# Graph kernel on one core: the path stage in four groups of ten tiles instead of five groups, with the first edge rows loaded by SyncE and a new order of GpSimd's work

## The chip, the cores and the metric

The kernel runs on one core of a Trainium2 chip. The core has a matrix engine (TensorE, PE in the profile), VectorE (DVE), ScalarE (ACT), GpSimd (POOL) and SyncE (SP), and 16 DMA engines that the queues of SyncE and GpSimd share. The metric is the time on the device of one execution, in microseconds (us).

## The reference

There are 10,000 nodes with 512 values each and 5,000 edges, sorted by their target `dst`, each edge with 512 values of its own. A row of 512 is 16 segments of 32. Cut to what matters:

```python
def layer0(x, edges, coeff, src, dst, paths):          # 64 paths (i1, i2, i3)
    x1 = x[src].reshape(-1, 16, 32)
    x2 = edges.reshape(-1, 16, 32)
    contrib = coeff[None, :, None] * x1[:, i1, :] * x2[:, i2, :]
    edge_out = zeros(5000, 16, 32).at[:, i3, :].add(contrib)
    return zeros(10000, 512).at[dst].add(edge_out.reshape(-1, 512))

def layer1(x, src, dst, W, b, gamma, beta):
    agg = segment_sum(x[src], dst); h = where(indegree > 0, agg, x)
    h = relu(h @ W.T + b)
    return (h - mean(h, axis=0)) * rsqrt(var(h, axis=0) + 1e-5) * gamma + beta

x = layernorm(x + layer0(x, edge_attr, ...))
x = layernorm(x + layer1(x, ...))
```

## The kernel before

The kernel has four stages: the path stage (layer 0 on the edges), the node stage (first layer norm and the product with W), a second pass over the edges (layer 1's sums) and the output. The change is in the first.

**Tiles and groups.** The 5,000 edges lie in 40 tiles of 128 places, each tile sharing one place with the one before (127 new edges a tile). Tiles are taken in groups; `SIZES`, `STARTS` and `ENDS` give them: 5, 10, 10, 10 and 5 tiles. For a group the rows x[src] and the edge rows of all its tiles lie side by side in `x_src[k]` and `x_edge[k]`, the results in `msg[k]`, with k the group's number modulo 2.

**VectorE** runs over the 64 paths of a group: line 939 multiplies a segment of x by the coefficient and a segment of the edge rows, for all tiles of the group in one instruction; line 947 adds the product to a segment of `msg`. The segments come out of registers, so each pair has register instructions ahead of it. Ahead of a group VectorE waits for its loads (`group_loaded`) and for its zeroed messages (`group_zeroed`); behind it it raises `path_done` by the number of tiles. The first group's messages are zeroed by VectorE itself, at line 837.

**TensorE and ScalarE** then sum a group's tiles one after the other. Line 547 puts the tile's target rows x[dst], which GpSimd gathers into one of four buffers (`ring`), into a PSUM bank; line 537 multiplies the messages by a 128x128 matrix that says which places have the same target, and adds. A sum that goes on in the next tile is carried by ScalarE (line 691). ScalarE copies the finished tile out (lines 713 and 714) into one of two buffers, and SyncE stores it (line 296). These sums run beside VectorE's work on the next group; behind the last group they run alone.

**GpSimd** issues its work in one order, through `gather` (line 421): loads of groups 0 and 1, a memset of group 1's messages (line 441), row gathers of tiles 0 to 3, then the loop over groups. In it, it waits for `path_done` of group g, loads group g + 2 (two gathers a tile) with the row gathers of group g's tiles between (`row_tile`, which waits for the sum four tiles earlier), zeroes the messages (`zero_group`, which waits for all sums of group g) and sends a third of the row numbers (`send_rows`, line 446, one small scatter a tile, into a table of where each node's sum stands). When all are sent, the table is read back (line 477).

**SyncE** first loads the row numbers (lines 280 to 282), then W, dst broadcast to all partitions, the coefficients, the path indices and b (lines 284 to 288), then stores the sums. Before the last sums it stores the same-matrix (line 303).

The input is sorted, so the branches that sort it first (`flag > 0`) are not taken.

Of the kernel before, what the change touches and what calls it, by code (L numbers as in the profile page):

```python
# [39 lines left out]
P = 128  # L40
# [4 lines left out]
def build(nc, x, src, dst, edge_attr, coeffs, paths, W, b, gamma, beta, out):  # L45
    N, D = x.shape
    E = src.shape[0]
# [3 lines left out]
    EPT = P - 1  # L51
    ET = 40
    assert (ET - 1) * EPT < E <= ET * EPT and E % ET == 0
    QB = ET * P + 1
# [4 lines left out]
    GT = 10  # L59
    SIZES = (5, 10, 10, 10, 5)  # L60
    STARTS = (0, 5, 15, 25, 35)
    ENDS = (5, 15, 25, 35, 40)
    NG = len(SIZES)
    BATCH = 5
# [8 lines left out]
    with es:  # L73
# [12 lines left out]
        eid_q = dram("eid_q", (QB, 1), I32)  # L86
# [7 lines left out]
        def q_view(t, start, steps):  # L94
            return bass.AP(t.tensor, start, steps)
# [19 lines left out]
        place_b = arena[:, 0:QB - 1]  # L115
        less_b = arena[:, QB:2 * QB - 1]
        scr_b = arena[:, 2 * QB:3 * QB - 1]
        dst_at = coef_at + 5 * NPATH + 4
# [75 lines left out]
        def p_edge(j, h):  # L194
# [18 lines left out]
            "carry0", "rank_step", "row_numbers", "rows_ready", "cols_psum", "same16_step", "same16_ready",  # L213
            "acc_zeroed", "negb_ready", "rows_v", "table_sent", "reloaded", "table_float", "away_ready", "table_clear",
        )}
# [60 lines left out]
        def _(sp):  # L276

            sp.wait_ge(S["pads_ready"], 7)
            for k, q, w in ((0, dst, P + 1), (1, src, P)):
# [3 lines left out]
                             ).then_inc(S["first_rows"], 16)  # L283
            sp.dma_start(wload, W.rearrange("(c o) i -> o c i", o=P)).then_inc(S["w_loaded"], 16)
            sp.dma_start(dst_bi[:, 1:E + 1], q_view(dst, 0, [[0, P], [1, E]])).then_inc(S["dstb_loaded"], 16)
            sp.dma_start(coef, q_view(coeffs, 0, [[0, P], [1, NPATH]])).then_inc(S["small_loaded"], 16)
            sp.dma_start(path_i.rearrange("p w s -> p (w s)"), q_view(paths, 0, [[3 * NPATH, 1], [1, 3 * NPATH]])).then_inc(S["small_loaded"], 16)
            sp.dma_start(negb[:], q_view(b, 0, [[0, P], [1, D]])).then_inc(S["small_loaded"], 16)

            sp.wait_ge(S["row_numbers"], 2)  # L290
# [3 lines left out]
            def store_sum(t, k):  # L294
                sp.wait_ge(S["sum_out"], t + 1)
                sp.dma_start(drows(sum0, t, P), ring[:, 4 + k, :]).then_inc(sum0_stored[k], 16)

            with sp.Fori(0, STARTS[-1] // 2) as i:
                for k in range(2):
                    store_sum(2 * i + k, k)  # L300
            store_sum(ET - 6, 0)
            sp.wait_ge(S["same16_ready"], ET // BATCH)
            sp.dma_start(same_d, same16[:].rearrange("p t e -> p (t e)")).then_inc(S["same_saved"], 16)
            store_sum(ET - 5, 1)
            for n in range(4):
# [59 lines left out]
        def _(pool):  # L365
# [26 lines left out]
            with pool.If(flag > 0):  # L392
# [18 lines left out]
                pool.dma_start(dst_bi, q_view(dst_q, 0, [[0, P], [1, QB]])).then_inc(S["reloaded"], 16)  # L411
                pool.wait_ge(S["reloaded"], 16 * 4)
            pool.sem_inc(S["edges_final"], 1)
# [5 lines left out]
            def gather(dest, table, index, at, rows, done, **bounds):  # L419

                pool.indirect_dma_start(dest, None, table, bass.IndirectOffsetOnAxis(index[0:rows, at:at + 1], 0),  # L421
                                        **bounds).then_inc(done, 16)

            def load_tile(g, c):
                k = g % 2
                gather(x_src[k][:, c * D:(c + 1) * D], x, srcc, STARTS[g] + c, P, group_loaded[k])
                gather(x_edge[k][:, c * D:(c + 1) * D], edge_attr, eidc, STARTS[g] + c, P, group_loaded[k])

            def row_tile(t, base, table, index):

                if t >= 4 or base:
                    pool.wait_ge(S["sum_done"], 2 * (base + t - 3))
                gather(ring[:, t % 4, :], table, index, t, P, rows_loaded[t % 4])
# [25 lines left out]
            pool.wait_ge(S["row_numbers"], 2)  # L459
            pool.wait_ge(S["table_clear"], 16)  # L460
            for g in range(NG):
                if g + 2 < NG:
                    pool.wait_ge(S["path_done"], ENDS[g])
                    for c in range(SIZES[g + 2]):
                        load_tile(g + 2, c)
                        if 4 <= STARTS[g] + c < ENDS[g]:
                            row_tile(STARTS[g] + c, 0, x, dstc)
                    for t in range(max(4, STARTS[g] + SIZES[g + 2]), ENDS[g]):
                        row_tile(t, 0, x, dstc)
                    zero_group(g + 2)  # L470
                    send_rows(g * ET // 3, (g + 1) * ET // 3)
                else:
                    for t in range(STARTS[g], ENDS[g]):
                        row_tile(t, 0, x, dstc)
                if g == NG - 3:
                    pool.wait_ge(S["table_sent"], 16 * ET)
                    pool.dma_start(tab_i, q_view(tab_d, 0, [[P, NT], [1, P]])).then_inc(S["table_loaded"], 16)
# [349 lines left out]
        def _(dve):  # L827
# [98 lines left out]
            for g in range(NG):  # L926
                k = g % 2
                size = SIZES[g]
                dve.wait_ge(group_loaded[k], 2 * 16 * sum(SIZES[k:g + 1:2]))
                if g == 0:  # L930
# [204 lines left out]
```

## Time and profile before

| | us |
|---|---|
| median of 3 runs (915.17 to 925.83) | 916.79 |
| profiled execution | 916.84 |
| its span, first to last instruction | 915.0 |
| VectorE busy | 731.7 (80%) |
| TensorE busy | 631.2 (69%) |
| ScalarE busy | 429.0 (47%) |
| GpSimd busy | 383.4 (42%) |

The profiled execution took 916.84 us, of which its span is 915.0 us. Rows of a timeline read: start, duration, engine, line, operation, output and input, how many were merged, and in brackets how long the engine stood idle before and what released it. Register instructions do not count as busy; an engine's queue (DVEq, SPq) is its sequencer. The path stage with its last sums takes the first 324 us.

### The profile page before, as it was taken

To read this page: it belongs to the slowest core of one execution; us is meant where nothing else is said; L and a number is where in the kernel's file an instruction comes from. 1 tells how busy PE (TensorE), PEld (TensorE's weight loads), DVE (VectorE), ACT (ScalarE), POOL (GpSimd) and SP (SyncE) were. 2 spreads that over 40 slices of the span, in tenths; PEclk is the share of its full clock that TensorE was granted. 3 is DMA by queue.
4 is the path that set the end of the run, shared out by engine and by line. 5 is a ranking of instruction groups with operands and counts; after the bars stand their busy time and mean duration, and the time that the engine had idled before them with its cause. 6 is when DMAs were issued, how large, how long until landed. Compare 5 with 4: busy or idle time off the path is not lost.

```text
span 915.0 us, 14947 instructions
## 1 busy us (share of the span) xinstructions
PE 631.2 (69%) x2292; PEld 394.3 (43%) x2292; DVE 731.7 (80%) x1842; ACT 429.0 (47%) x976; POOL 383.4 (42%) x384
## 2 busy tenths in 40 slices
PE   0003203504526448899999898996999999999997
PEld 0002102303325336677777677773555423233332
DVE  3578999999977448999999889996777557677775
ACT  3002302321616246677667666774777234344444
POOL 4763856677563022223222222221555524444440
PEclk9999657966859679999999999998999989999999
DMA  6742706707417347667767766764889568888885
GB/s 237 210 119 84 215 1 192 246 23 212 135 49 236 132 154 234 228 240 245 243 238 245 235 221 232 245 216 160 253 270 284 169 218 262 267 275 279 275 278 189
DMA packets 96176, 188.69 MB, mean 206 GB/s; under 512 B 18026, under 2 KB 18232, under 8 KB 95742
## 3 DMA queue, kind: packets, MB, share of 16 engines
q1 hardware_dynamic: 69470, 130.01, 41.4%
q0 software_dynamic: 26656, 58.21, 22.0%
q14 instruction: 43, 0.35, 0.2%
q8 instruction: 7, 0.11, 0.1%
HBM read 129.16 MB, written 83.78 MB: 233 GB/s over the span
## 4 chain that ended last, share of the span: by engine, by line
PE 24%; DMA 20%; issue 20%; DVE 15%; DVEq 12%; ACT 5%; SPq 1%; POOL 1%; ACTq 1%; POOLq 0%
DVEq L939 8%; DMA ring<-sum,node_row 7%; DMA ring<-in_x 5%; DVE arena L939 5%; DMA ring<-z_d,cols_i 4%; DVEq L947 4%; DVE stat L972 3%; PE p_sum L668 3%; DVE acc L1030 3%; DVE arena L947 3%; DMA ring<-x_d 3%; PE p_sum L640 2%; PE p_t L668 2%; PE p_z L668 2%; ACT sq L776 2%
## 5 line engine op out<-in xcount | busy, mean ns | idle before, releaser
L939 DVE SCALAR_TENSOR_TENSOR arena<-arena 128x320 f32 (+1 forms) x320 | 153.8, 481 | 36.7 <-issue 14.2
L421 POOL DMA_INDIRECT ring<-sum,node_row x79 | 83.4, 1056 | 219.9 <-DMA ring<-in_x 197.2
L772 ACT ACTIVATE stdv<-mv,epsc 128x1 f32<-128x1 f32 (+1 forms) x158 | 46.5, 294 | 193.1 <-DVE mv L976 193.0
L947 DVE TENSOR_TENSOR arena<-arena 128x320 f32 (+1 forms) x320 | 133.6, 417 | 3.5 <-DVE arena L947 1.8
L588 PE MATMUL p_z<-W_hi,x_hi 128*128 128x512 f32 (+1 forms) x316 | 124.2, 393 | 0.0
L589 PE MATMUL p_z<-W_lo,x_hi 128*128 128x512 f32 (+1 forms) x316 | 124.2, 393 | 0.0
L421 POOL DMA_INDIRECT arena<-sum,node_row x79 | 78.7, 997 | 107.7 <-DVE arena L1094 88.3
L585 PE MATMUL p_z<-W_hi,x_lo 128*128 128x512 f32 (+1 forms) x316 | 92.8, 416 | 24.2 <-DVE x_lo L995 20.6
L547 PE MATMUL p_z<-ring,ident 128*128 128x256 f32 x80 | 25.4, 446 | 107.6 <-DMA ring<-in_x,cols_i 105.6
L547 PE MATMUL p_t<-ring,ident 128*128 128x256 f32 x80 | 27.4, 475 | 71.8 <-DMA ring<-in_x,cols_i 69.5
L585 PEld LDWEIGHTS p_z<-W_hi,x_lo 128*128 128x128 f32 (+1 forms) x316 | 53.4, 188 | 46.9 <-issue 39.5
L972 DVE BATCH_NORM_STATS2 stat<-ring 128x6 f32<-128x512 f32 (+1 forms) x79 | 54.3, 688 | 17.3 <-DMA ring<-sum,node_row 17.1
L547 PEld LDWEIGHTS p_z<-ring,ident 128*128 128x128 f32 x80 | 16.7, 221 | 114.0 <-issue 106.1
L588 PEld LDWEIGHTS p_z<-W_hi,x_hi 128*128 128x128 f32 (+1 forms) x316 | 59.5, 188 | 14.0
L589 PEld LDWEIGHTS p_z<-W_lo,x_hi 128*128 128x128 f32 (+1 forms) x316 | 59.4, 188 | 13.7
L755 ACT ACTIVATE ring<-ring,nmr,rstd 128x512 f32<-128x512 f32 (+1 forms) x79 | 64.9, 822 | 0.4 <-DVE nmr L985 0.4
L421 POOL DMA_INDIRECT ring<-z_d,cols_i x40 | 41.6, 1040 | 50.4 <-PE p_t L537 16.9
L421 POOL DMA_INDIRECT arena<-in_x,cols_i x40 | 40.1, 1002 | 50.7 <-DVEq L958 28.6
L1017 DVE TENSOR_TENSOR acc<-acc,sq 128x512 f32<-128x512 f32 (+1 forms) x79 | 54.6, 692 | 6.4 <-ACT sq L776 2.9
L1030 DVE SCALAR_TENSOR_TENSOR acc<-arena,noedge,acc 128x512 f32<-128x512 f32 (+1 forms) x79 | 58.8, 745 | 0.0
L776 ACT ACTIVATE sq<-arena,noedge 128x512 f32 (+2 forms) x79 | 57.2, 725 | 1.4 <-DVE arena L1006 1.4
L421 POOL DMA_INDIRECT ring<-in_x,cols_i x40 | 39.9, 998 | 41.4 <-PE p_z L537 26.3
(171 smaller groups left out, 1386.3 us busy)
## 6 DMA issues: line engine op xcount, KB each, us to landing
ring<-in_x SPq DMA_DIRECT2D x78, 256.0 KB, 2.7
x_d<-ring SPq DMA_DIRECT2D x78, 256.0 KB, 2.6
z_d<-arena SPq DMA_DIRECT2D x78, 256.0 KB, 2.0
ring<-x_d SPq DMA_DIRECT2D x78, 256.0 KB, 2.9
sum<-ring SPq DMA_DIRECT2D x60, 256.0 KB, 3.7
out<-xT SPq DMA_DIRECT2D x26, 256.0 KB, 2.7
out<-WT SPq DMA_DIRECT2D x26, 256.0 KB, 2.6
out<-acc SPq DMA_DIRECT2D x26, 256.0 KB, 2.6
```

The source lines that it names most:

```text
L421: pool.indirect_dma_start(dest, None, table, bass.IndirectOffsetOnAxis(index[0:rows, at:at + 1], 0), **bounds).then_inc(done, 16)
L547: pe.matmul(p_edge(j, h), ident0[:], ring[:, j % 4, halves[h]], start=True, stop=False)
L585: mm = pe.matmul(p_z[k][0:rows, :], x1_lo[:, c, 0:rows], W_hi[:, c, :], start=(c == 0), stop=False)
L588: pe.matmul(p_z[k][0:rows, :], x1_hi[:, k, c, 0:rows], W_hi[:, c, :], start=False, stop=False)
L589: mm = pe.matmul(p_z[k][0:rows, :], x1_hi[:, k, c, 0:rows], W_lo[:, c, :], start=False, stop=(c == KD - 1))
L668: pe.matmul(p_out[slot][0:rows, :], ident[0:rows, 0:rows], zcols(n)[0:rows], start=False, stop=True).then_inc(S["res_ready"], 1)
L755: act.activation(ring[0:rows, slot, :], ring[0:rows, slot, :], ACT.Identity, scale=col(rstd, slot)[0:rows], bias=col(nmr, slot)[0:rows]).t ...
L776: act.activation(sq[0:rows, par, :], rows_in, ACT.Square, scale=mask).then_inc(S["sq_ready"], 1)
L939: dve.scalar_tensor_tensor(prod[n % 4].rearrange("p (t s) -> p t s", s=EXT)[:, 0:size, :], part(x_src[k], src, size), coef[:, n:n + 1], pa ...
L947: dve.tensor_tensor(to, to, prod[n % 4].rearrange("p (t s) -> p t s", s=EXT)[:, 0:size, :], ALU.add).then_inc(S["path_step"], 1)
L972: dve.bn_stats(stat6[0:rows, slot % 2, :], rin).then_inc(S["stats6"], 1)
L1030: dve.scalar_tensor_tensor(acc[0:rows, 0, :], rows_in, mask, acc[0:rows, 0, :], ALU.mult, ALU.add).then_inc(S["acc_ready"], 1)
```

## The change

The groups become four of ten tiles. The edge rows of the first group are loaded by SyncE, as plain rows ahead of its other loads, and GpSimd gathers only x for that group. W and dst go behind the small loads. GpSimd sends the first 20 row numbers ahead of its loop and ten in each of the first two rounds, and gathers the row tile four ahead of the one that the loop stands at. The store of the same-matrix follows the new groups. (In the branch for unsorted input the first edge tiles are gathered again; it is not taken, and left out here with the scratch space that it needs.)

```diff
-    SIZES = (5, 10, 10, 10, 5)
-    STARTS = (0, 5, 15, 25, 35)
-    ENDS = (5, 15, 25, 35, 40)
+    SIZES = (10, 10, 10, 10)
+    STARTS = (0, 10, 20, 30)
+    ENDS = (10, 20, 30, 40)
...
-            sp.dma_start(wload, W.rearrange("(c o) i -> o c i", o=P)).then_inc(S["w_loaded"], 16)
-            sp.dma_start(dst_bi[:, 1:E + 1], q_view(dst, 0, [[0, P], [1, E]])).then_inc(S["dstb_loaded"], 16)
+            for t in range(SIZES[0]):
+                tile_rows = x_edge[0][:, t * D:(t + 1) * D]
+                if t:
+                    sp.dma_start(tile_rows, edge_attr[t * EPT - 1:t * EPT + EPT, :]).then_inc(S["first_edges"], 16)
+                else:
+                    sp.dma_start(tile_rows[0:1], edge_attr[0:1, :]).then_inc(S["first_edges"], 16)
+                    sp.dma_start(tile_rows[1:16], edge_attr[0:15, :]).then_inc(S["first_edges"], 16)
+                    sp.dma_start(tile_rows[16:P], edge_attr[15:EPT, :]).then_inc(S["first_edges"], 16)
             sp.dma_start(coef, q_view(coeffs, 0, [[0, P], [1, NPATH]])).then_inc(S["small_loaded"], 16)
...
             sp.dma_start(negb[:], q_view(b, 0, [[0, P], [1, D]])).then_inc(S["small_loaded"], 16)
+            sp.dma_start(wload, W.rearrange("(c o) i -> o c i", o=P)).then_inc(S["w_loaded"], 16)
+            sp.dma_start(dst_bi[:, 1:E + 1], q_view(dst, 0, [[0, P], [1, E]])).then_inc(S["dstb_loaded"], 16)
...
-            store_sum(ET - 6, 0)
             sp.wait_ge(S["same16_ready"], ET // BATCH)
             sp.dma_start(same_d, same16[:].rearrange("p t e -> p (t e)")).then_inc(S["same_saved"], 16)
-            store_sum(ET - 5, 1)
+            for t in range(STARTS[-1], ET - 4):
+                store_sum(t, t % 2)
...
                 gather(x_src[k][:, c * D:(c + 1) * D], x, srcc, STARTS[g] + c, P, group_loaded[k])
-                gather(x_edge[k][:, c * D:(c + 1) * D], edge_attr, eidc, STARTS[g] + c, P, group_loaded[k])
+                if g:
+                    gather(x_edge[k][:, c * D:(c + 1) * D], edge_attr, eidc, STARTS[g] + c, P, group_loaded[k])
...
+            send_rows(0, ET // 2)
             for g in range(NG):
                 if g + 2 < NG:
                     pool.wait_ge(S["path_done"], ENDS[g])
-                    for c in range(SIZES[g + 2]):
+                for c in range(SIZES[g]):
+                    if g + 2 < NG:
                         load_tile(g + 2, c)
-                        if 4 <= STARTS[g] + c < ENDS[g]:
-                            row_tile(STARTS[g] + c, 0, x, dstc)
-                    for t in range(max(4, STARTS[g] + SIZES[g + 2]), ENDS[g]):
-                        row_tile(t, 0, x, dstc)
+                    if STARTS[g] + c + 4 < ET:
+                        row_tile(STARTS[g] + c + 4, 0, x, dstc)
+                if g + 2 < NG:
                     zero_group(g + 2)
-                    send_rows(g * ET // 3, (g + 1) * ET // 3)
-                else:
-                    for t in range(STARTS[g], ENDS[g]):
-                        row_tile(t, 0, x, dstc)
+                    send_rows((g + 2) * ET // 4, (g + 3) * ET // 4)
...
-                dve.wait_ge(group_loaded[k], 2 * 16 * sum(SIZES[k:g + 1:2]))
+                dve.wait_ge(group_loaded[k], 16 * (2 * sum(SIZES[k:g + 1:2]) - (0 if k else SIZES[0])))
+                if g == 0:
+                    dve.wait_ge(S["first_edges"], 16 * (SIZES[0] + 2))
```

The line numbers of the changed kernel differ from those before: GpSimd's gathers are at line 436 instead of 421, its memset of messages at 457 instead of 441, its sends at 462 instead of 446.

The first place is SyncE's queue at the start, behind the loads of the row numbers. Before (`arena` is the large buffer that holds the groups, W and dst; `negb` is b; `tab_d` is the table):

```order
L284 DMA arena<-in_L_gnn_W 128x4x512
L285 DMA arena<-in_dst 128x5000
L286 DMA arena<-in_L_gnn_path_coeffs 128x64
L287 DMA arena<-in_L_gnn_path_indices 1x192
L288 DMA negb<-in_L_gnn_b 128x512
L291 DMA tab_d<-node_row 128x79
```

And now:

```order
L289 DMA arena<-in_edge_attr 1x512
L290 DMA arena<-in_edge_attr 15x512
L291 DMA arena<-in_edge_attr 112x512
L287 DMA arena<-in_edge_attr 128x512 x9
L292 DMA arena<-in_L_gnn_path_coeffs 128x64
L293 DMA arena<-in_L_gnn_path_indices 1x192
L294 DMA negb<-in_L_gnn_b 128x512
L295 DMA arena<-in_L_gnn_W 128x4x512
L296 DMA arena<-in_dst 128x5000
L299 DMA tab_d<-node_row 128x79
```

Twelve transfers of edge rows stand ahead of all else, and W and dst have moved behind the small loads.

The second place is GpSimd's queue from the memset of group 1's messages to the first loads of group 2 (`ring` takes the rows of a tile to be summed, `acc` is cleared for the node stage). Before:

```order
L441 MEMSET arena 128x5120
L421 DMA ring<-in_x,cols_i 128x512 x4
L457 MEMSET acc 128x512
L458 MEMSET acc 128x512
L421 DMA arena<-in_x,cols_i 128x512
L421 DMA arena<-in_edge_attr,cols_i 128x512
```

And now:

```order
L457 MEMSET arena 128x5120
L436 DMA ring<-in_x,cols_i 128x512 x4
L473 MEMSET acc 128x512
L474 MEMSET acc 128x512
L462 DMA tab_d<-row_ids,cols_i 10112x1 x20
L436 DMA arena<-in_x,cols_i 128x512
L436 DMA arena<-in_edge_attr,cols_i 128x512
L436 DMA ring<-in_x,cols_i 128x512
```

Twenty sends stand ahead of the first load of group 2, and a row gather stands behind the first pair of loads already.

The third place is the end of GpSimd's part in the path stage, from the last memset of messages on (`sq` takes the table). Before:

```order
L441 MEMSET arena 128x2560
L446 DMA tab_d<-row_ids,cols_i 10112x1 x14
L477 DMA sq<-tab_d 79x128
L421 DMA ring<-in_x,cols_i 128x512 x15
L421 DMA ring<-sum,node_row 128x512 x78
```

And now:

```order
L457 MEMSET arena 128x5120
L462 DMA tab_d<-row_ids,cols_i 10112x1 x10
L491 DMA sq<-tab_d 79x128
L436 DMA ring<-in_x,cols_i 128x512 x16
L436 DMA ring<-sum,node_row 128x512 x78
```

The last row gathers are those of tiles 24 to 39 where they were those of tiles 25 to 39, and they now stand in two rounds of the loop with no load between them.

## Rows read from the trace of the kernel before

**Rows 1.** The chain that ended last, 0 to 345 us, share by line

```profile
by line: issue 32.9%; DVEq L939 20.5%; DVE arena L939 12.2%; DVEq L947 9.5%; DVE arena L947 7.2%; POOL arena L421 2.5%; DMA ring<-sum,node_row 1.8%; DMA sum<-ring 1.6%; DMA arena<-in_edge_attr,cols_i 1.1%; DVEq L937 1.0%; PE p_z L537 0.8%; 
```

**Rows 2.** VectorE's timeline: first product of each group, and the last sum

```profile
30.09 0.87 DVE L939 SCALAR_TENSOR_TENSOR arena<-arena 128x160 f32 x2 [11.67 <-DMA arena<-in_edge_attr,cols_i]
...
82.08 1.04 DVE L939 SCALAR_TENSOR_TENSOR arena<-arena 128x320 f32 x2 [0.42 <-issue]
...
140.23 1.03 DVE L939 SCALAR_TENSOR_TENSOR arena<-arena 128x320 f32 x2 [0.69 <-DVE arena L947]
...
198.45 1.04 DVE L939 SCALAR_TENSOR_TENSOR arena<-arena 128x320 f32 x2 [0.70 <-DVE arena L947]
...
256.61 0.92 DVE L939 SCALAR_TENSOR_TENSOR arena<-arena 128x160 f32 x2 [0.68 <-DVE arena L947]
...
307.52 0.32 DVE L947 TENSOR_TENSOR arena<-arena 128x160 f32 x1 [0.29 <-DVE arena L947]
```

**Rows 3.** Groups of instructions by form, VectorE, 0 to 330 us: the products

```profile
L939 DVE SCALAR_TENSOR_TENSOR arena<-arena 128x320 f32 x192 | 104.6, 546 | 3.5 <-issue 2.1 <-DVE arena L947 1.4
...
L939 DVE SCALAR_TENSOR_TENSOR arena<-arena 128x160 f32 x128 | 49.2, 385 | 33.2 <-issue 12.2 <-DMA arena<-in_edge_attr,cols_i 11.7 <-DVE arena L947 0.7
```

**Rows 4.** Busy time by engine in one large group (columns PE, PEld, DVE, ACT, POOL)

```profile
198.40:256.60 58.20, 22.89 (x80) 17.52 (x80) 56.32 (x128) 19.48 (x66) 38.51 (x37) 0.71 0.46 137
```

**Rows 5.** GpSimd's timeline: first load of group 2, a memset, first and last send

```profile
81.91 0.95 POOL L421 DMA_INDIRECT arena<-in_x,cols_i  x1 [19.67 <-DVEq L958]
...
109.00 4.38 POOL L441 MEMSET arena<- 128x5120 f32 x1
113.56 1.15 POOL L446 DMA_INDIRECT tab_d<-row_ids,cols_i  x1 [0.18 <-issue]
...
129.96 0.98 POOL L446 DMA_INDIRECT tab_d<-row_ids,cols_i  x1 [0.30 <-issue]
```

**Rows 6.** Timeline of the head, 0 to 60 us

```profile
1.36 2.19 DVE L837 MEMSET arena<- 128x2560 f32 x1 [1.36 <-PEq L1124]
...
3.69 0.43 SPq L284 DMA_DIRECT2D arena<-in_L_gnn_W  x1
...
5.44 0.22 DVE L839 CAST ring<-sq 40x129 f32<-40x129 int32 x1 [1.89 <-DMA sq<-in_src]
...
14.03 1.16 POOL L421 DMA_INDIRECT arena<-in_x,cols_i  x1 [10.81 <-issue]
15.29 1.28 ACT L678 ACT_TABLE_LOAD   x1 [15.29 <-DMA arena<-in_dst]
...
25.52 0.95 POOL L421 DMA_INDIRECT arena<-in_edge_attr,cols_i  x1 [0.30 <-issue]
```

**Rows 7.** Windows of the head (columns as rows 4, then clock, DMA share, GB/s)

```profile
6.00:8.00 2.00, 0.19 (x2) 0.08 (x2) 0.42 (x2) 0.00 (x0) 0.00 (x0) 1.00 1.03 394
...
6.00:14.00 8.00, 1.04 (x8) 0.79 (x8) 3.05 (x17) 0.00 (x0) 0.00 (x0) 1.00 1.07 433
16.00:52.00 36.00, 0.00 (x0) 0.00 (x0) 19.17 (x64) 7.84 (x10) 27.47 (x30) 1.00 0.73 207
```

**Rows 8.** Timelines of ScalarE and GpSimd: copies of tiles 25 and 33, row gathers

```profile
273.01 0.36 ACT L713 COPY ring<-p_z 128x256 f32<-128x256 f32 x1
...
290.94 0.37 ACT L713 COPY ring<-p_z 128x256 f32<-128x256 f32 x1 [1.27 <-DMA sum<-ring]
...
285.88 1.09 POOL L421 DMA_INDIRECT ring<-in_x,cols_i  x1 [0.69 <-PE p_z L537]
287.61 1.02 POOL L421 DMA_INDIRECT ring<-in_x,cols_i  x1 [0.63 <-PE p_t L537]
...
146.27 1.02 POOL L421 DMA_INDIRECT ring<-in_x,cols_i  x1 [0.30 <-issue]
...
150.19 0.96 POOL L421 DMA_INDIRECT ring<-in_x,cols_i  x1 [0.31 <-PE p_z L537]
```

**Rows 9.** GpSimd's timeline: the first gather of the node stage

```profile
323.87 1.02 POOL L421 DMA_INDIRECT ring<-sum,node_row  x1 [12.17 <-DMA sum<-ring]
```

More of the change, by code:

```diff
@@ L115, in build @@
         place_b = arena[:, 0:QB - 1]
-        less_b = arena[:, QB:2 * QB - 1]
-        scr_b = arena[:, 2 * QB:3 * QB - 1]
+        less_b = arena[:, QB - 1:2 * (QB - 1)]
+        scr_b = arena[:, 3 * (QB - 1):4 * (QB - 1)]
         dst_at = coef_at + 5 * NPATH + 4
@@ L213, in build @@
             "carry0", "rank_step", "row_numbers", "rows_ready", "cols_psum", "same16_step", "same16_ready",
-            "acc_zeroed", "negb_ready", "rows_v", "table_sent", "reloaded", "table_float", "away_ready", "table_clear",
+            "acc_zeroed", "negb_ready", "rows_v", "table_sent", "reloaded", "table_float", "away_ready", "table_clear", "first_edges", "edges_again",
         )}
@@ L411, in _ @@
                 pool.dma_start(dst_bi, q_view(dst_q, 0, [[0, P], [1, QB]])).then_inc(S["reloaded"], 16)
-                pool.wait_ge(S["reloaded"], 16 * 4)
+                again = sort_i[:, 0, 0:SIZES[0]]
+                pool.dma_start(again, q_view(eid_q, 0, [[1, P], [EPT, SIZES[0]]]), allow_slow_non_contiguous=True).then_inc(S["reloaded"], 16)
+                pool.wait_ge(S["reloaded"], 16 * 5)
+                pool.wait_ge(S["first_edges"], 16 * (SIZES[0] + 2))
+                for t in range(SIZES[0]):
+                    pool.indirect_dma_start(x_edge[0][:, t * D:(t + 1) * D], None, edge_attr,
+                                            bass.IndirectOffsetOnAxis(again[:, t:t + 1], 0)).then_inc(S["edges_again"], 16)
+                pool.wait_ge(S["edges_again"], 16 * SIZES[0])
             pool.sem_inc(S["edges_final"], 1)
```

## The prediction

> **What bounds the kernel now.** I first read the chain of work that ended last, for the stretch up to the node stage (0 to 345 us). Nearly everything that carries a name there belongs to VectorE's path loop, lines 939 and 947, and the largest share, "issue", is time for which the profile shows no other wait [rows 1]. So the question is how long VectorE takes from the first product to the last sum of the path stage, and what stands ahead of and behind that.
>
> The timeline of VectorE gives the five groups by the start of their first product: 30.09, 82.08, 140.23, 198.45 and 256.61 us, and the last sum ends at 307.52 + 0.32 = 307.84 us [rows 2]. Ten tiles take 58.15, 58.22 and 58.16 us from start to start. Five tiles take 51.99 us (first group) and 51.23 us (last group, to its last sum). Half the columns cost 0.88 of the time. The groups of instructions say why: the product takes 385 ns on 160 columns and 546 ns on 320 [rows 3], yet 51.2 us over 64 paths is 0.80 us for a path in a small group and 58.2 us is 0.91 us in a large one: what the sequencer does for each pair is nearly the same for either width.
>
> The reader should also see that nobody makes VectorE wait between the groups. In a whole large group VectorE is busy 56.32 of 58.20 us, GpSimd 38.51 [rows 4], and GpSimd stood still for 19.67 us ahead of its first loads for group 2, released by VectorE's queue [rows 5].
>
> **The change, part by part.** The sum is made against the profiled execution, 916.84 us (its span of 915.0 us and 1.84 us around it). The median of the runs shown is 916.79, so the two agree.
>
> *Four groups for five.* Before, the path stage runs 307.84 - 30.09 = 277.75 us. After, it is three groups of 58.18 us (the mean above) from start to start and a last one to its last sum. The old fifth group's first product came 0.68 us after the sum before it [rows 2], so a last group counts 57.5 us. That makes 3 x 58.18 + 57.5 = 232.0 us, a gain of **45.7 us**.
>
> *The head.* The first group now needs ten gathers of x by GpSimd and ten edge tiles by SyncE, where before GpSimd alternated five and five: ten gathers either way. They start at 14.03, and the tenth was issued at 25.52 + 0.95 = 26.47 [rows 6]; the first product, released by it, came 3.6 us later [rows 2]. By issue alone the start stays at 30.1 us. Two things can push it. First, VectorE's memset of the first messages doubles: the old one is 2.19 us from 1.36 to 3.55, the new one ends near 5.74, while the row numbers land at 5.42 (their conversion began at 5.44) [rows 6]. That puts 0.3 us on the chain to the first gather. Second, SyncE's queue carries 2.62 MB of edges ahead of the small loads (0.29 MB), W (1.05 MB) and the broadcast of dst (2.56 MB). Before, dst was through at 15.29 us, when ScalarE went on, and the gathers had just begun [rows 6]; now dst runs beside them. I take the DMA engines' work from the windows: at 6 to 14 us, SyncE's loads alone, 433 GB/s at a share of 1.07; at 16 to 52 us, almost gathers alone, 207 GB/s at a share of 0.73, which is 284 GB/s at full share [rows 7]. SyncE's 6.5 MB at 433 GB/s is 15.0 us, the gathers' 2.62 MB at 284 is 9.2 us, together 24.2 us. Data began to move about 2 us after W's issue at 3.69, so all is through at about 30 us, the edge of the old start. If SyncE's 2 KB rows move only at the gathers' 284 GB/s, edges, small loads and W are 13.9 us, dst 5.9, gathers 9.2: 29 us from 5.6 on, and with some 1.5 us of landing the start is 36. I take 31.5 us, **+1.4 us**, near the first bound, because W comes in 2 KB rows too and its stretch, 6 to 8 us, moved 394 GB/s [rows 7]. The ends are +0.3 and +5.9.
>
> The small loads (path words, coefficients, b) now stand behind the edges. They hide behind the ten gathers, which run to 30 us; without that cover a microsecond late there would be one on the path. W and dst come last; they are wanted for the sums, which now begin near 90 us, and hide behind the first group.
>
> One rule speaks against this part. The Trainium skill (Trainium Kernel Development and Optimization, Key Constraints) says that transfers issued by SyncE, ScalarE and GpSimd run on the same 16 DMA engines and interleave, so that a second issuer saves only issue time. The share of 0.73 agrees that there is room to save: the gathers are held by their issue, not by the engines. If the engines gave no more than the window shows, rival 1 follows.
>
> *GpSimd's order.* Ahead of the loop 20 row numbers are sent. GpSimd's work ahead of the loop ended at 81.91 - 19.67 = 62.24 us; 20 sends at 1.37 us (twelve steps from 113.56 to 129.96) end near 89.6 us [rows 5], just as the first group ends near 89.7. They fill the old idle time; without it 27 us would stand ahead of group 2's loads, which 11 us of spare time (below) would not hide. Then each of two rounds is 30 gathers at 1.30 us (three in 150.19 - 146.27 [rows 8]), 39.2 us, a memset of 4.38 us [rows 5] and 10 sends, 13.7 us: 57.3 us against VectorE's 58.2. The next group needs only the gathers, the memset and a landing of 3.6 us, 47 us: 11 us to spare. What queues behind the new wait for a sum in each step is the next tile's loads; the sums finish every 2.24 us [rows 8], the loop takes 3.9 us a step, so this costs nothing. The load of the table and the store of the same-matrix both move to before the last group's end, under VectorE's work. Tiles 10 to 13, 20 to 23 and 30 to 33 find their rows ready when a group ends, which is off the chain in all groups but the last.
>
> *The tail.* Ten tiles are summed after the last path instead of five. Before, from 307.84 to GpSimd's first node gather at 323.87 are 16.0 us [rows 2, 9]. The five more tiles are priced by the fourth group's ten, summed with rows and stores alone in flight: copies of tile 25 and tile 33 begin at 273.01 and 290.94, 17.93 us for 8 tiles, 2.24 us each [rows 8]. That is **+11.2 us**. The lower bound is the pace of two neighbouring row gathers, each released by a sum, 1.73 us (285.88 to 287.61), 8.7 us; the upper is the pace with three gathers a tile, 3.92 us (146.27 to 150.19), 19.6 us [rows 8]. The nearest row is the first: in the tail GpSimd gathers only the rows of tiles 34 to 39.
>
> *Sum:* 916.84 - 45.7 + 1.4 + 11.2 = **883.7 us**. Node stage, second edge pass and output are not touched.
>
> **The rivals.**
> 1. *The DMA engines hold the head.* If both queues together move no more than the gather window's 207 GB/s, 9.2 MB from 5.6 us on take 44 us and the first group starts at 50, not 30: 916.84 - 45.7 + 19.9 + 11.2 = 902.2 us, within 2%. For it: that window is long and even. Against it: SyncE's loads alone moved 433 GB/s [rows 7].
> 2. *The tail goes at the gathers' pace*, because each row gather waits for the sum four tiles earlier: 916.84 - 45.7 + 1.4 + 19.6 = 892.1 us. For it: neighbouring row gathers of the fourth group were each released by a sum [rows 8]. Against it: there the pace was 2.24 us all the same.
> 3. *GpSimd becomes the bound, and the kernel is slower.* Each round of 30 gathers, memset and landing must fit into 58.2 us, so it binds from a mean of 1.67 us per gather (1.30 + 11 / 30). To eat the whole gain in two rounds, 2 x (30 x (p - 1.30) - 11) = 33.1, it takes p = 2.22 us; at 2.4 us the time is 883.7 + 2 x (33 - 11) = 927.7 us. For it: these rounds hold every gather of a group and the rows. Against it: the same mix of three gathers a tile went at 1.30 us each [rows 8].
>
> **How the numbers follow.** The forecast has 0.78, its own range 878 to 890 us: 916.84 - 45.7 + 0.3 + 8.7 = 880.1 at one end, 888.2 with a start at 36 us at the other, and 2 us for what is not modelled. Rival 2 has 0.10, rival 1 0.06, rival 3 0.03, and 0.03 is left for a gain larger than the bounds. The range is 878 to 893 us, which takes in rival 2. A difference of 2% is about what a measurement of this kernel tells from no change, so faster means below 898.5: 0.78 + 0.10 + 0.03 and a little of rival 1, 0.92. The same: 0.05. Slower: 0.03.
>
> **What will show it.** VectorE's timeline should have four groups, with first products near 31.5, 89.7, 147.9 and 206 us and a last sum near 263.5. The first product's releaser should be a gather of x. GpSimd should wait for VectorE ahead of each round. The first node gather should come near 291 us, with copies of the last ten tiles some 2.2 us apart. From there on the trace should be the old one, shifted. I am wrong if a large group takes more than 58.2 us, if the first product waits for the edges past 36 us, or if the last ten tiles wait for rows.

## The result and the profile after

The changed kernel takes 880.76 us (median of 4 runs, 874.6 to 883.49) against 915.98 us before; the ratio is 0.9596, 95% interval 0.9544 to 0.9647. Its profiled execution took 883.49 us, with a span of 881.7 us. The forecast was 883.7 us, range 878 to 893.

VectorE's timeline of the changed kernel, first product of each group and the last sum, answers to [rows 2]:

```profile
32.99 1.05 DVE L955 SCALAR_TENSOR_TENSOR arena<-arena 128x320 f32 x2 [14.07 <-DMA arena<-in_x,cols_i]
...
91.38 1.10 DVE L955 SCALAR_TENSOR_TENSOR arena<-arena 128x320 f32 x2 [0.42 <-issue]
...
149.58 1.03 DVE L955 SCALAR_TENSOR_TENSOR arena<-arena 128x320 f32 x2 [0.69 <-DVE arena L963]
...
207.83 1.04 DVE L955 SCALAR_TENSOR_TENSOR arena<-arena 128x320 f32 x2 [0.70 <-DVE arena L963]
...
264.80 0.49 DVE L963 TENSOR_TENSOR arena<-arena 128x320 f32 x1 [0.30 <-DVE arena L963]
```

Four groups, 58.39, 58.20 and 58.25 us from start to start, the last 57.46 us to its last sum at 265.29. The first waits for a gather of x, as forecast; behind it none waits for another engine.

GpSimd's timeline, the first loads of groups 2 and 3, the memset of group 3's messages and the first gather of the node stage, answers to [rows 5, 9]:

```profile
90.65 0.99 POOL L436 DMA_INDIRECT arena<-in_x,cols_i  x1 [1.54 <-DVEq L974]
...
149.22 0.99 POOL L436 DMA_INDIRECT arena<-in_x,cols_i  x1 [2.00 <-DVEq L974]
...
187.45 4.38 POOL L457 MEMSET arena<- 128x5120 f32 x1
...
291.57 1.02 POOL L436 DMA_INDIRECT ring<-sum,node_row  x1 [12.45 <-DMA sum<-ring]
```

GpSimd has done a whole round, its sends included, 1.5 to 2.0 us before VectorE releases it. What VectorE waits for is done earlier: the memset of group 3's messages ends at 191.83, 16.0 us ahead of that group's first product.

So the two profiled executions divide in this way, in us:

| part | before | after | change | forecast |
|---|---|---|---|---|
| to the first product | 30.09 | 32.99 | +2.9 | +1.4 |
| first product to last sum | 277.75 | 232.30 | -45.45 | -45.7 |
| last sum to first node gather | 16.03 | 26.28 | +10.25 | +11.2 |
| from there to the end of the span | 591.1 | 590.1 | -1.0 | 0 |
| total | 916.84 | 883.49 | -33.35 | -33.1 |

The totals also hold the 1.8 us of an execution that lie outside its span.

The head, timelines of VectorE, GpSimd and ScalarE and windows (columns as [rows 4], then clock, DMA share, GB/s), answers to [rows 6, 7]:

```profile
1.89 4.33 DVE L851 MEMSET arena<- 128x5120 f32 x1 [1.89 <-issue]
6.14 0.16 DVE L853 CAST ring<-sq 40x129 f32<-40x129 int32 x1
```

```profile
14.53 1.16 POOL L436 DMA_INDIRECT arena<-in_x,cols_i  x1 [11.31 <-issue]
...
26.02 0.95 POOL L436 DMA_INDIRECT arena<-in_x,cols_i  x1 [0.31 <-issue]
```

```profile
26.66 1.28 ACT L692 ACT_TABLE_LOAD   x1 [26.66 <-DMA arena<-in_dst]
```

```profile
6.00:14.00 8.00, 1.05 (x8) 0.79 (x8) 3.62 (x20) 0.00 (x0) 0.00 (x0) 1.00 0.97 326
16.00:30.00 14.00, 0.00 (x0) 0.00 (x0) 1.99 (x9) 3.33 (x2) 10.65 (x12) 1.00 1.02 412
```

The first gather starts 0.50 us later than before, the tenth ends at 26.97, and the first product comes 6.0 us behind it where it was 3.6. SyncE's loads, most of them edge rows, moved 326 GB/s from 6 to 14 us, and from 16 to 30 us the DMA engines were full (share 1.02). ScalarE shows when dst had landed: 26.66 us, where it was 15.29.

The tail, ScalarE's copies of tiles 30, 33 and 39:

```profile
268.24 0.36 ACT L727 COPY ring<-p_t 128x256 f32<-128x256 f32 x1
...
275.22 0.37 ACT L727 COPY ring<-p_z 128x256 f32<-128x256 f32 x1 [0.85 <-DMA sum<-ring]
...
287.10 0.37 ACT L727 COPY ring<-p_z 128x256 f32<-128x256 f32 x1 [1.39 <-DMA sum<-ring]
```

Nine tiles in 18.86 us, 2.10 us each.

### The profile page after: what moved, and what is told of

It reads as the page before. It is cut to its first block, busy times and chain, and to the rows that moved or that the text cites. A ratio compares the mean times of both kernels' runs of the same rounds, so it can differ in the third digit from the quotient of the medians.

```text
span 881.7 us, 14289 instructions
## 1 busy us (share of the span) xinstructions
PE 626.6 (71%) x2292; PEld 392.1 (44%) x2292; DVE 710.3 (81%) x1714; ACT 428.8 (49%) x976; POOL 371.0 (42%) x373
## 4 chain that ended last, share of the span: by engine, by line
PE 26%; DMA 21%; issue 18%; DVE 16%; DVEq 10%; ACT 6%; SPq 1%; POOL 1%; ACTq 1%; POOLq 0%
DMA ring<-sum,node_row 7%; DVEq L955 6%; DMA ring<-in_x 6%; DVE arena L955 5%; DMA ring<-z_d,cols_i 4%; DVE stat L988 4%; DVE acc L1046 3%; DVEq L963 3%; PE p_t L682 3%; PE p_t L654 3%; PE p_z L682 3%; PE p_z L654 2%; ACT sq L790 2%; DMA ring<-x_d 2%; DVE arena L963 2%
## 5 line engine op out<-in xcount | busy, mean ns | idle before, releaser
L955 DVE SCALAR_TENSOR_TENSOR arena<-arena 128x320 f32 x256 | 140.1, 548 | 18.3 <-DMA arena<-in_x,cols_i 14.1
L963 DVE TENSOR_TENSOR arena<-arena 128x320 f32 x256 | 124.2, 485 | 2.6 <-DVE arena L963 1.5
L551 PE MATMUL p_t<-arena,same 128*128 128x256 f32 x80 | 25.3, 447 | 115.3 <-ACT arena L705 86.7
L551 PEld LDWEIGHTS p_t<-arena,same 128*128 128x128 f32 x80 | 17.2, 221 | 119.9 <-issue 88.2
L561 PE MATMUL p_t<-ring,ident 128*128 128x256 f32 x80 | 23.5, 420 | 60.6 <-DMA ring<-in_x,cols_i 59.3
L1110 DVE TENSOR_TENSOR arena<-arena,p_misc 128x512 f32 (+2 forms) x79 | 53.6, 681 | 5.0 <-issue 2.8
```

Source lines behind the costliest of these rows:

```text
L955: dve.scalar_tensor_tensor(prod[n % 4].rearrange("p (t s) -> p t s", s=EXT)[:, 0:size, :], part(x_src[k], src, size), coef[:, n:n + 1], pa ...
L963: dve.tensor_tensor(to, to, prod[n % 4].rearrange("p (t s) -> p t s", s=EXT)[:, 0:size, :], ALU.add).then_inc(S["path_step"], 1)
L1110: dve.tensor_tensor(zcols(n)[0:rows], zcols(n)[0:rows], p_misc[0:rows, :], ALU.mult).then_inc(S["scaled"], 1)
```

## The experiments

The part up to the first node gather repeats within a microsecond between profiles of one kernel; what comes behind does not (below). So the places in the trace carry the verdicts here, and the totals stand beside them. First products and node gathers are quoted from the timelines of VectorE and GpSimd. Each ratio is taken to the kernel before, run beside it on the same chip. That kernel's medians go from 915.98 to 925.22 us over the groups of runs, so times of two experiments are compared by ratio where they stand in different groups.

**The changed kernel again, and the kernel before again** (no edit).

> The changed kernel once more, for its spread and as a neighbour of the other runs on this chip. Every theory expects what was measured: 874 to 884 us, median near 881, four groups of 58.2 us, a first product near 33 us.

> The kernel before once more, for a second profile. Its path stage and last sums should stand where they stood: first product at 30.1 us, first node gather at 323.9. What comes behind may differ by some us, as it does between two profiles of the changed kernel, 590.1 and 583.1 us; then that part says nothing on the change. Total 914 to 919 us.

The changed kernel: 880.55 us (876.97 to 885.88), ratio 0.9625 (0.9585 to 0.9664). First product 32.70, first node gather 292.09, and from there 583.1 us to the end of its span of 875.2, against 590.1 in the first profile. The kernel before: 917.58 us (912.33 to 920.94), ratio 0.9989 (0.9948 to 1.003), first product 29.83, first node gather 324.62, and 594.2 us behind it against 591.1. The node stage, the second edge pass and the output hold no changed instruction and scatter by 7 us between two profiles of one kernel: a difference of a few microseconds in a total says nothing on the path stage.

**GpSimd gathers the first edges again.**

```diff
-            for t in range(SIZES[0]):      # SyncE's loads of the first edge tiles
-                ...
             def load_tile(g, c):
-                if g:
-                    gather(x_edge[k]...)
+                gather(x_edge[k]...)
```

> Four groups, but GpSimd gathers the first group's edge rows again, so twenty gathers stand ahead of the first product. Theory (the head is bound by GpSimd's issue, 1.25 us a gather): the last of twenty is issued near 14.5 + 20 x 1.25 = 39.6 us and lands 3.6 us later, first product near 43.2 us instead of 33.0, so about 10 us slower than the changed kernel: 891 us. Rival (the DMA engines bound the head, the bytes are the same whoever issues them): first product at 33 to 35 us, 881 to 883 us.

889.7 us (886.73 to 893.41), ratio 0.9694 (0.9657 to 0.9732). VectorE's first product and GpSimd's first node gather:

```profile
43.25 1.06 DVE L937 SCALAR_TENSOR_TENSOR arena<-arena 128x320 f32 x2 [28.65 <-DMA arena<-in_edge_attr,cols_i]
```

```profile
301.61 1.02 POOL L421 DMA_INDIRECT ring<-sum,node_row  x1 [12.34 <-DMA sum<-ring]
```

The first product is 10.3 us later and the node gather 10.0: the expectation that GpSimd's issue bounds the head holds, and SyncE's edge loads are worth 10 us of the change. Without them four groups would still be 3% faster.

**SyncE's edges alone, five groups.**

```diff
-    SIZES = (10, 10, 10, 10)
+    SIZES = (5, 10, 10, 10, 5)        # and GpSimd's loop and SyncE's stores as before
```

> Only SyncE's edge rows on the kernel before: five groups of 5, 10, 10, 10, 5 and GpSimd's old order, the first five edge tiles by SyncE. Theory (the gain is the fifth group's instructions): the head gets shorter by up to five gathers, 6 us, less what W and dst take from the gathers, first product at 24 to 28 us, groups as before, 910 to 914 us. Rival (the gain came from moving loads off GpSimd): most of the 35 us appear here, 880 to 890 us.

906.03 us (903.61 to 907.43) against 917.23, ratio 0.9875 (0.9844 to 0.9906).

```profile
26.53 0.87 DVE L957 SCALAR_TENSOR_TENSOR arena<-arena 128x160 f32 x2 [10.72 <-DMA arena<-in_x,cols_i]
```

```profile
319.96 1.02 POOL L436 DMA_INDIRECT ring<-sum,node_row  x1 [11.52 <-DMA sum<-ring]
```

The first product moved from 30.09 to 26.53, where the theory put it, and the node gather from 323.87 to 319.96, 3.9 us. The total fell by 11 us, more than was expected; 585.6 us lie behind the node gather, which two profiles of the changed kernel bracket (583.1 and 590.1). Most of the 35 us are not here: the rival falls. The two profiles of the kernel before have 591.1 and 594.2 us there. Where the other 7 us of this run come from stays open.

**GpSimd's old order, four groups.**

```diff
-            send_rows(0, ET // 2)
...
-                    if STARTS[g] + c + 4 < ET:
-                        row_tile(STARTS[g] + c + 4, 0, x, dstc)
+                        if 4 <= STARTS[g] + c < ENDS[g]:
+                            row_tile(STARTS[g] + c, 0, x, dstc)
...
+                    send_rows(g * ET // 2, (g + 1) * ET // 2)
```

> Four groups and SyncE's edge rows, but GpSimd's old order: no row numbers ahead of the loop, twenty in each of the first two rounds, a group's own row tiles between the loads. Theory (GpSimd's order is hidden under VectorE): a round is 39 + 4.4 + 27 = 71 us, so the second begins 11 us late, but its loads and memset end 47 us later, near 208 us, where group 3 begins: 0 to 2 us slower than the changed kernel, 881 to 883 us. Rival (four groups need the new order): VectorE waits 10 us or more ahead of group 2 or group 3, or the last ten sums wait for rows, 892 us or more.

888.19 us (883.56 to 891.93), ratio 0.9672 (0.9633 to 0.9711). GpSimd's memset of group 3's messages, VectorE's first product of group 3, the first node gather:

```profile
207.15 4.37 POOL L457 MEMSET arena<- 128x5120 f32 x1 [6.55 <-PE p_z L553]
```

```profile
212.09 1.04 DVE L957 SCALAR_TENSOR_TENSOR arena<-arena 128x320 f32 x2 [4.71 <-POOL arena L457]
```

```profile
301.85 1.02 POOL L436 DMA_INDIRECT ring<-sum,node_row  x1 [12.97 <-DMA sum<-ring]
```

The theory falls here; the wait of 10 us that the rival named does not come either, it is 4.71 us. GpSimd issues the row gather of a group's last tile at the end of its round, then stands 6.55 us for that tile's sum before it may clear the messages; VectorE waits 4.71 us for the memset. The last path ends at 269.61 instead of 265.29. And the tail is 32.2 us instead of 26.3: group 2's rows stood behind the sends, so its last sum was copied out just before the last path ended, and the two batches of the same-matrix that ScalarE makes ahead of the last group came behind it. ScalarE's timeline has them here:

```profile
268.97 0.37 ACT L729 COPY ring<-p_z 128x256 f32<-128x256 f32 x1 [2.70 <-DMA sum<-ring]
...
269.70 1.57 ACT L714 ACTIVATE arena<-arena,cols 128x128 f32<-128x128 f32 x5
...
274.93 0.30 ACT L700 CAST same<-same 128x128 f32<-128x128 bf16 x1
```

In the changed kernel they run from 230.40 to 235.64, under the path loop. Together the node gather is 10.3 us later. The order is not hidden.

**The rows four ahead, without the early sends.**

```diff
-            send_rows(0, ET // 2)
-                    send_rows((g + 2) * ET // 4, (g + 3) * ET // 4)
+                    send_rows(g * ET // 2, (g + 1) * ET // 2)
```

> The changed kernel without the twenty row numbers ahead of the loop: twenty in each of the two rounds. The row tiles stay four ahead. It splits the run with the old order. If the row order was what cost there: the second round ends its loads and memset near 205 us, ahead of group 3 at 207.8, no wait of VectorE, the first node gather near 292 us as in the changed kernel. If the early sends were what counted: VectorE waits 4 us or more ahead of group 3 and the first node gather comes near 302 us.

884.49 us (880.54 to 887.64), ratio 0.9589 (0.9518 to 0.9661).

```profile
207.71 1.04 DVE L954 SCALAR_TENSOR_TENSOR arena<-arena 128x320 f32 x2 [0.70 <-DVE arena L962]
```

```profile
291.90 1.02 POOL L436 DMA_INDIRECT ring<-sum,node_row  x1 [12.70 <-DMA sum<-ring]
```

Group 3 starts on time, and the node gather stands where the changed kernel has it. So of GpSimd's new order the row gathers four tiles ahead are worth the 10 us, and beside them the early sends nothing. They do give room: here the memset of group 3's messages ended at 204.17, 3.5 us ahead of the group, where the changed kernel has 16.0.

**W and dst held back.**

```diff
+            sp.wait_ge(group_loaded[0], 16 * SIZES[0])
             sp.dma_start(wload, ...)
             sp.dma_start(dst_bi[:, 1:E + 1], ...)
```

> SyncE issues W and dst only when the first group's ten gathers have landed. Theory (the gathers were late because dst ran beside them): the tenth gather lands 3.6 us after its issue at 26.97, first product near 30.6 us instead of 32.7 to 33.0, everything up to the node stage 2.3 us earlier. Rival (the edge rows alone fill the engines): first product stays near 33 us.

881.81 us (877.48 to 883.16), ratio 0.9547 (0.948 to 0.9615).

```profile
30.53 1.03 DVE L956 SCALAR_TENSOR_TENSOR arena<-arena 128x320 f32 x2 [13.09 <-DMA arena<-in_x,cols_i]
```

```profile
289.54 1.02 POOL L437 DMA_INDIRECT ring<-sum,node_row  x1 [12.55 <-DMA sum<-ring]
```

The first product is at 30.53: that is 2.2 to 2.5 us earlier than in the two profiles of the changed kernel, the price of W and dst running beside the gathers. The remaining 0.4 us goes with VectorE's longer memset. The total does not show 2 us clearly: the ratio is below the changed kernel's 0.9596 and 0.9625, but the intervals overlap.

**Constant segments, five groups and four.**

```diff
-                    src, edge, to_seg[n] = (segment(word[0], n, r) for r in range(3))
+                    src, edge, to_seg[n] = ((7 * n + 5 * r + n // SEGS) % SEGS * EXT for r in range(3))
```

> The kernel before, with the segments of the 64 paths as constants (it leaves out that they come from the path indices), so that no register instruction stands between VectorE's pairs. Theory (a small group is bound by the sequencer, a large one by VectorE's own work): a pair of 160 columns falls from 0.77 to about 0.54 us (385 + 319 less the overlap of 160 ns that the large pairs show), a small group to 36 us, a large group stays at 56 to 58; path stage 240 to 245 us instead of 278, total near 880 us. Rival (every pair has a fixed cost in the engine): small groups stay at 50 us, total near 912.

> The same constants in the changed kernel. Theory: its four large groups are bound by VectorE and keep 56 to 58 us, total 872 to 880 us; so the gain of four groups over five falls from 36 us to under 10. Rival: the gain stays at 30 us or more, total near 847 or 880 with before near 912.

982.14 us (977.92 to 986.37), ratio 1.0645 (1.0542 to 1.0748), and 938.18 us (933.83 to 942.54), ratio 1.0168 (1.0068 to 1.0269): in time both are slower than the kernel before. On VectorE the theory nearly holds. With five groups, first product and last sums of the first small group, first products of the three large ones and of the last small one (its last sum ended at 336.25):

```profile
28.73 0.69 DVE L937 SCALAR_TENSOR_TENSOR arena<-arena 128x160 f32<-128x160 f32 x2 [10.07 <-DMA arena<-in_edge_attr,cols_i]
...
62.22 0.71 DVE L945 TENSOR_TENSOR arena<-arena 128x160 f32<-128x160 f32 x2
...
72.88 1.05 DVE L937 SCALAR_TENSOR_TENSOR arena<-arena 128x320 f32<-128x320 f32 x2 [9.30 <-POOL arena L441]
...
129.00 1.06 DVE L937 SCALAR_TENSOR_TENSOR arena<-arena 128x320 f32<-128x320 f32 x2 [0.57 <-DVE arena L945]
...
221.60 1.04 DVE L937 SCALAR_TENSOR_TENSOR arena<-arena 128x320 f32<-128x320 f32 x2 [37.02 <-POOL arena L441]
...
302.03 0.71 DVE L937 SCALAR_TENSOR_TENSOR arena<-arena 128x160 f32<-128x160 f32 x2 [24.85 <-POOL arena L441]
```

A small group takes 34.2 us instead of 51.2, 0.53 us a path (0.54 expected); a large one 56.1 instead of 58.2. A small group was bound by the sequencer, a large one nearly by VectorE's own work. The timelines say it pair by pair. With registers most pairs of 160 columns come every 0.77 us, with constants every 0.53. Most pairs of 320 columns come every 0.86 to 0.87 us either way; most of the 2.1 us lies in four or five pairs of a group that take 1.1 to 1.4 us in the changed kernel, and that are missing with constants. Counted on VectorE alone, five groups would be 2 x 34.2 + 3 x 56.1 = 236.7 us and four 224.4: the gain of four groups would be 12 us instead of 45. That is a count and not a total: the totals still differ by 44 us, as the rival has it, but with other causes, so they cannot decide between the two. VectorE now waits for GpSimd, with five groups ahead of three of them, 9.30, 37.02 and 24.85 us, with four groups ahead of two:

```profile
183.44 1.06 DVE L953 SCALAR_TENSOR_TENSOR arena<-arena 128x320 f32<-128x320 f32 x2 [39.85 <-POOL arena L457]
...
262.57 1.05 DVE L953 SCALAR_TENSOR_TENSOR arena<-arena 128x320 f32<-128x320 f32 x2 [23.57 <-POOL arena L457]
```

And from the last sum to the first node gather five groups need 46.0 us, four 26.1. GpSimd's groups of instructions up to 340 us, with five groups:

```profile
L421 POOL DMA_INDIRECT arena<-in_edge_attr,cols_i x40 | 97.2, 2431 | 12.2 <-issue 12.2
L446 POOL DMA_INDIRECT tab_d<-row_ids,cols_i x40 | 57.1, 1427 | 11.8 <-issue 11.8
```

The edge gathers take 2431 ns in the mean, where they took 981; three of the forty make up more than half of it, with 14.6, 20.4 and 17.8 us. With four groups one gather stood until the group's end (VectorE's last sum of it ended at 87.41):

```profile
67.26 1.42 POOL L436 DMA_INDIRECT ring<-in_x,cols_i  x1 [0.30 <-issue]
68.99 18.72 POOL L436 DMA_INDIRECT ring<-in_x,cols_i  x1 [0.30 <-issue]
```

That is the forecast's third rival, GpSimd as the bound, in a kernel that the forecast did not speak of.

**One segment from a register.**

```diff
+                    src = segment(word[0], n, 0)
+                    edge, to_seg[n] = ((7 * n + 5 * r + n // SEGS) % SEGS * EXT for r in (1, 2))
```

> Of the three segments of a path only that of x comes from a register; the other two are constants (it leaves out two thirds of the path indices). Theory (GpSimd was held in the run with constants because VectorE left it no gap): some register instructions stand between the products again, so GpSimd's gathers go out at 0.95 to 1.0 us as in the changed kernel, no wait of VectorE for GpSimd, total near 880 us. Rival (it is not the gap but how dense the products are, and with few register instructions VectorE is as dense as with none): gathers at 1.4 us and single ones that wait to the end of a group, total above 900.

983.77 us (983.22 to 984.33), ratio 1.0732 (1.0694 to 1.0769). GpSimd's groups of instructions up to 380 us, and its longest send:

```profile
L436 POOL DMA_INDIRECT ring<-in_x,cols_i x40 | 131.7, 3293 | 30.1 <-PE p_t L551 14.7 <-issue 7.8 <-PE p_z L551 7.6
```

```profile
114.68 29.96 POOL L462 DMA_INDIRECT tab_d<-row_ids,cols_i  x1 [0.30 <-issue]
```

The theory of a gap that any register instruction leaves falls: GpSimd is held more, not less, up to 36.0 us for one row gather. Most pairs come every 0.86 us here and with constants, and every 0.86 to 0.87 us in the changed kernel, where GpSimd's gathers take 0.97 to 0.99 us in the mean. One difference is on record: the four or five longer pairs of a group come only with the full set of register instructions. Whether they let GpSimd through, or something else does, is not settled by these runs.

**Four buffers for the sums, and both improvements together.**

```diff
-                act.copy(ring[:, 4 + k, halves[0]], p_edge(j, 0))
+                act.copy(sums[k][:, halves[0]], p_edge(j, 0))      # k = t % 4, two of them in xT
```

> The changed kernel with four buffers for the finished sums instead of two (two of the node stage's buffers that are free until then). Theory (the last ten tiles are paced by ScalarE, which waits for the store two tiles earlier, 5.0 us over five waits behind the last path): path end near 265.2 us as before, first node gather 2 to 5 us earlier, 286.5 to 289.5 instead of 291.6 to 292.1. Rival (the stores themselves are the limit): the stores queue instead, first node gather near 291 to 292.

> Four buffers for the sums, and W and dst held back until the first gathers have landed. Theory (the two gains add): first product near 30.5 us, path end near 262.8, first node gather at 284 to 287 us, total 4 to 8 us below the changed kernel, 873 to 877. Rival (they do not add, or what comes behind takes them back): 880 us or more.

Four buffers alone: 883.17 us (881.51 to 885.4), ratio 0.9642 (0.9612 to 0.9672); last path at 264.82, first node gather:

```profile
289.90 1.02 POOL L439 DMA_INDIRECT ring<-sum,node_row  x1 [11.22 <-DMA sum<-xT]
```

The tail is 25.1 us against 26.3 and 27.1. ScalarE's waits for stores are gone, but they had covered part of its other waits, and the last stores still have to land: 1 to 2 us, below what was expected, and not to be seen in the total. Both together:

```profile
29.90 1.05 DVE L959 SCALAR_TENSOR_TENSOR arena<-arena 128x320 f32 x2 [11.57 <-DMA arena<-in_x,cols_i]
```

```profile
287.31 1.02 POOL L440 DMA_INDIRECT ring<-sum,node_row  x1 [11.31 <-DMA sum<-xT]
```

875.71 us (873.77 to 877.59), ratio 0.9546 (0.9518 to 0.9574). The node gather is 4.3 to 4.8 us earlier than in the changed kernel, and the median 5 us lower. It has the lowest median here. Its interval stands apart from that of four buffers alone, run beside it; of the changed kernel's two intervals it overlaps the first and stands apart from the second. By ratio it is level with W and dst held back alone, 0.9547. So that the two gains add is shown in the trace, up to the node gather, and not in the total.

## Why the forecast came out, and where its steps failed

**Four groups for five**, -45.7 forecast, -45.45 measured. The large group kept its 58.2 us. The reason given, that the sequencer's work for a pair hardly depends on the width, is borne out for small groups by the constants (51.2 to 34.2 us). For a large group it was put too simply: there VectorE's own work is the longer of the two, 56.1 of 58.2 us. The forecast called itself wrong for a large group above 58.2 us; 58.39 and 58.25 are above it, by too little to change the sum.

**The head**, +1.4 forecast, +2.9 measured. This term was sized too low; its bounds, +0.3 and +5.9, hold it. The step that failed is the choice of W's window of 394 GB/s for the edge rows: they moved 326, so dst ran with full DMA engines until 26.66 us, beside the gathers. That window was not W's alone. In the old trace W landed 5.6 us behind its issue, at 9.3 us, and from 4 to 9.3 us the engines moved 315 GB/s, 1.67 MB, of which W is 1.05: other loads, with dst issued at 4.16 among them, moved beside it. Holding W and dst back gives 2.2 to 2.5 us again. The 0.3 us for the memset measured 0.4 to 0.5; the memset also began 0.53 us later.

**Issue more than the engines.** Rival 1, in which the DMA engines hold the head until 50 us, did not come; they held it for the 2.2 to 2.5 us above. The Trainium skill (Trainium Kernel Development and Optimization, Key Constraints) says that a second issuer saves only issue time, since all transfers share the same engines. The run with GpSimd's gathers agrees: the twentieth gather was issued by 39.74 us, 12.8 us behind the tenth of the changed kernel, but the first product followed 3.5 us behind it instead of 6.0. So SyncE's loads save 12.8 us of issue, and the shared engines take 2.5 us back.

**GpSimd's order**, priced at nothing. In the changed kernel that is what it costs: GpSimd waits for VectorE by 1.54 and 2.00 us, and the spare time ahead of a group, put at 11 us, is 16.0. The cover named for the early sends, GpSimd's old idle time, was there, but they did not need it: put behind the loads, they cost nothing either. The step that failed is the rows. The forecast called the rows four tiles ahead off the chain in all groups but the last; the old order shows that they are worth 4 us ahead of group 3 and 6 us in the tail. What was overlooked is that the memset of a group's messages waits for the last sum two groups earlier, and that sum for its row, and that ScalarE's work for a group waits for the sums of the group before.

**The tail**, +11.2 forecast, +10.25 measured: 2.10 us a tile against 2.24. The price was taken from a neighbouring stretch without its cause; the run with four buffers shows that waits for the two buffers are 1 to 2 us of it. Rival 2, at 3.92 us a tile, did not come.

**What comes behind** was forecast as the old trace, shifted. It nearly is, but two profiles of one kernel differ by up to 7 us there. The kernel before has 591.1 and 594.2 us, the eight profiles of kernels with four groups and all segments from registers 583.1 to 590.3. So a gain of a few microseconds there is not excluded, and no run separates it from the scatter. The agreement of 883.7 with the profiled 883.49 is in part luck: the head came 1.5 us dearer, the tail 0.95 cheaper and the rest 1.0 shorter; the median is 880.76.

## What to carry to other kernels

Where an engine's instructions are built from registers, look for the width at which its own work becomes longer than the sequencer's; below it wider instructions are nearly free. Here most pairs of 160 columns took 0.77 us and of 320 columns 0.87, so two groups of five tiles cost 103 us where one of ten costs 58. When a group's buffers are cleared behind the last sum of an earlier group, issue that sum's inputs first and whatever nobody waits for last. A large load that nobody needs yet can be held until the first loads on the path have landed; here that was worth 2.2 to 2.5 us in the trace.

## What was not expected of the hardware

The time of GpSimd's indirect transfers changed with what VectorE ran: gathers took 0.98 us each beside the products with three register segments. With constants many took 1.42 us, the edge gathers 2.43 us in the mean, and single gathers stood for 18.7 us (constants) and 36.0 us (one register), a send for 30.0 us, while most of VectorE's pairs of 320 columns came at nearly the same pace. The Trainium skill (SBUF — State Buffer, Who interferes with whom) says that a VectorE instruction with two inputs in SBUF contends with a GpSimd instruction that reads SBUF. Products and sums here have two such inputs and the gathers read their indices there, so the long gathers agree with it. By the same rule the gathers of the changed kernel should be held too, and at 0.98 us they are not; no run here explains that, and none shows that the port is the cause.
